# Layer 0's steps in a new order on three engines, with alternating score products and more idle products

**Trace summary.** How to read it: one execution, slowest core, us unless ns; L and a number is a source line. 1 busy time by engine, 2 the same in 40 slices (tenths; PEclk the granted TensorE clock), 3 DMA queues, 4 the chain that set the end, 5 groups by cost and what they waited for, 6 DMA issues and landing times.

```text
span 209.6 us, 3389 instructions; the slowest of 8 cores (202.9 to 209.6 us)
## 1 busy us (share of the span) xinstructions
PE 183.9 (88%) x1215; PEld 145.7 (70%) x1215; DVE 154.2 (74%) x349; ACT 106.0 (51%) x213; POOL 100.6 (48%) x154
## 2 busy tenths in 40 slices
PE   0489899999999999996899888999999889998492
PEld 0387878888798988875599667877776768855110
DVE  1558815599863679879483747999999999893953
ACT  0084715067815749223001373678989986778000
POOL 8013799104300230003942396007999998958700
PEclk9999999999859999999695899999999999999969
DMA  5997000000000000000000000000001992000004
GB/s 162 279 311 235 2 2 3 3 2 3 3 0 0 3 0 0 5 0 0 0 0 0 3 0 0 0 3 0 2 0 40 198 197 41 0 0 2 0 3 150
DMA packets 2467, 8.65 MB, mean 41 GB/s; under 512 B 361, under 2 KB 510, under 8 KB 2450
## 3 DMA queue, kind: packets, MB, share of 16 engines
q1 hardware_dynamic: 2450, 8.43, 15.1%
HBM read 5.17 MB, written 0.79 MB: 28 GB/s over the span
## 4 chain that ended last, share of the span: by engine, by line
PE 54%; DVE 14%; ACT 12%; issue 7%; DMA 7%; POOL 2%; SPq 2%; DVEq 0%; ACTq 0%; POOLq 0%
PE bank L573 46%; DMA wqkv_in<-in_wqkv 4%; DMA v_edges<-v_upper 3%; PE bank L650 3%; POOL image L557 2%; DVE hid_upper L1379 1%; PE bank L856 1%; DVE bst L1274 1%; ACT scores L1032 1%; PE bank L636 1%; PE bank L714 1%; DVE hid_lower L1381 1%; DVE w1s L1287 1%; DVE hp_vector L1595 1%; DVE hp_vector L1598 1%
## 5 line engine op out<-in xcount | busy, mean ns | idle before, releaser
L507 POOL TENSOR_TENSOR rs<-ve,neg_half 128x2 f32<-128x2 f32 x12 | 8.4, 697 | 31.1 <-DVE ve L1268 30.6
L573 PE MATMUL bank<-first_constants 128*128 128x128 f32 x62 | 10.5, 329 | 8.3 <-DMA first_constants<-in_first 8.3
L557 POOL TENSOR_TENSOR image<-image,h 128x512 f32<-128x512 f32 x8 | 10.3, 1323 | 13.9 <-ACT h L1143 13.9
L1508 DVE SCALAR_TENSOR_TENSOR bank<-vt_padded,first_constants,bank 128x512 f32<-128x512 f32 x23 | 15.6, 751 | 0.0
L564 POOL TENSOR_TENSOR hp_tail<-hp_tail,hp 128x512 f32<-128x512 f32 x11 | 14.4, 1309 | 1.6
L573 PEld LDWEIGHTS bank<-first_constants 128*128 128x128 f32 x62 | 9.3, 233 | 8.3 <-DMA first_constants<-in_first 8.3
L564 POOL TENSOR_TENSOR hp_tail<-hp_tail,h 128x512 f32<-128x512 f32 x10 | 13.5, 1354 | 3.3 <-ACT h L1172 2.1
L573 PE MATMUL bank<-v_edges,diag_hp_edges 128*128 128x512 f32 x48 | 14.5, 431 | 0.0
L516 POOL TENSOR_TENSOR diag_v<-first_constants,tap_weights 128x128 fp32r<-128x128 f32 x36 | 13.1, 402 | 0.0
L1063 ACT ACTIVATE hid<-bank,bias 128x512 f32<-128x512 f32 x12 | 7.9, 685 | 9.2 <-PE bank L573 9.2
L1487 DVE SCALAR_TENSOR_TENSOR image<-raw,first_constants,image 128x512 f32<-128x512 f32 x16 | 11.1, 759 | 0.0
(11 more groups left out here) (282 smaller groups left out, 555.3 us busy)
## 6 DMA issues: line engine op xcount, KB each, us to landing
late_constants<-in_late SPq DMA_DIRECT2D x1, 996.0 KB
w_in<-in_w SPq DMA_DIRECT2D x1, 768.0 KB, 10.6
wqkv_in<-in_wqkv SPq DMA_DIRECT2D x1, 704.0 KB, 9.0
wl_in<-in_wl SPq DMA_DIRECT2D x1, 640.0 KB, 13.8
v_edges<-v_upper SPq DMA_DIRECT2D x2, 315.0 KB, 5.5
v_edges<-v_lower SPq DMA_DIRECT2D x2, 315.0 KB, 6.6
v_edges<-v_upper SPq DMA_DIRECT2D x2, 288.0 KB, 3.6
v_edges<-v_lower SPq DMA_DIRECT2D x2, 288.0 KB, 5.8
```

The costliest lines, as they stand in the source:

```text
L507: chain.done(gp.tensor_tensor(rs[:, h, own], ve[:, h, own], neg_half[:, own], ALU.pow))
L557: gp.tensor_tensor(dst, dst, image(products[n % RING]), ALU.add).then_inc(taps_kq, 1)
L573: return pe.matmul(dst, lhsT, rhs, start=start, stop=stop, skip_group_check=True)
L1508: op = dve.scalar_tensor_tensor(dst, pix, w, acc, ALU.mult, ALU.add)
```

**Timings so far.**

| what | us |
|---|---|
| median of 2 timed runs | 215.28 (210.79 and 219.77) |
| profiled execution | 211.33 |
| its span, slowest core (core 2) | 209.6 |
| spans of the 8 cores | 202.9 to 209.6 |
| TensorE busy in the span | 183.9 (88%) |
| VectorE, ScalarE, GpSimd busy | 154.2, 106.0, 100.6 |
| TensorE busy from 24 to 40, 40 to 56, 56 to 66, 66 to 76, 76 to 96 us | 15.83, 15.55, 9.68, 10.00, 20.00 |
| VectorE busy in the same stretches | 6.39, 15.13, 4.30, 8.12, 16.37 |
| VectorE's cast of a `hid` tile (line 1379), the one at 96.96 us | 0.42 |

**Computes.**

```python
def _L0_conv_ref(x, qkv_w, ...):                 # windows 8x8, shift 4, 8 heads of 24
    win = layernorm(win, ln1_g, ln1_b)
    qkv = (win @ qkv_w + qkv_b).reshape(Bw, N, 3, HEADS, HEAD_DIM)
    ...
    attn = jax.nn.softmax(jnp.einsum('bhnd,bhmd->bhnm', q, k), axis=-1)
    out = jnp.einsum('bhnm,bhmd->bhnd', attn, v)
    out = out @ proj_w + proj_b
    ...
    xh = xh[:, :H, :W, :] + x_skip
    h = layernorm(xh, ln2_g, ln2_b)
    h = jax.nn.gelu(h @ mlp_w1 + mlp_b1, approximate=False) @ mlp_w2 + mlp_b2
    return jnp.transpose(h, (0, 3, 1, 2))
...
x = x + _L0_conv_ref(_gn(x), ...)
x = x + _L1_conv_ref(_gn(x), ...)
```

**Patch.** The three step lists of layer 0 get a new order. Among other moves: `bk` of half 0 runs ahead of `fold v`, `bk` of half 1 ahead of all `q` and `k`; VectorE's lower parts of `w1` and `wl` move from among its score steps to behind the first `O` steps; TensorE's `out 0 1` moves behind the last `hid`. The score products of two row groups are issued alternately, one product of each in turn, for four pairs. A ScalarE step `probe` applies a GELU to one column ahead of the first `hid`. GpSimd's clears wait for VectorE's last cast of `hid` rather than for ScalarE's last read. Idle products go from 4 to 10 and from 6 to 10 at the second group norm and at layer 1's first transposes, and 4 and 9 new ones stand ahead of the first `in` and `bk`.

```diff
@@ -80,7 +80,7 @@
 
 LOWER_AT = 2
 
-KEEP_CLOCK = {("gn", 0): 2, ("gn", 1): 4, ("in2", 0, 0): 6,
+KEEP_CLOCK = {("gn", 0): 2, ("in", 0, 0): 4, ("bk", 0, 0): 9, ("gn", 1): 10, ("in2", 0, 0): 10,
               ("bkl", 0, 0): 5, ("proj", Q0, 0): 6, ("proj", VT, 0): 8}
 EDGES_LATE = 8
 
@@ -103,31 +103,34 @@
 
 
 
-PE_STEPS = [("fold", "qk"), ("in", 0), ("in", 1), ("fold", "v"), ("bk", 0), ("fold", "w1", 0), ("q", 0, 1), ("q", 0, 0),
-            ("k", 0, 0), ("k", 0, 1), ("bk", 1), ("S", 0, 0), ("v", 0, 0), ("v", 0, 1), ("S", 0, 1), ("q", 1, 0),
-            ("k", 1, 0), ("k", 1, 1), ("S", 0, 3), ("S", 0, 2), ("PT", 0, 0), ("q", 1, 1), ("v", 1, 0), ("S", 1, 0),
-            ("v", 1, 1), ("PT", 0, 1), ("S", 1, 1), ("PT", 0, 3), ("PT", 0, 2), ("S", 1, 2), ("fold", "proj"), ("PT", 1, 0),
-            ("S", 1, 3), ("O", 0, 0), ("O", 0, 1), ("OT", 0, 0), ("PT", 1, 1), ("OT", 0, 1), ("PT", 1, 2), ("PT", 1, 3),
-            ("xh", 0, 0), ("xh", 0, 1), ("O", 1, 0), ("O", 1, 1), ("fold", "w1", 1), ("OT", 1, 0), ("bk2", 0), ("OT", 1, 1),
-            ("xh", 1, 0), ("xh", 1, 1), ("hid", 0, 0), ("hid", 0, 1), ("hid", 0, 2), ("hid", 0, 3), ("hid", 0, 4),
-            ("hid", 0, 5), ("bk2", 1), ("out", 0, 0), ("hid", 1, 0), ("hid", 1, 1), ("out", 0, 1), ("hid", 1, 2),
-            ("hid", 1, 3), ("hid", 1, 4), ("hid", 1, 5), ("out", 1, 1), ("out", 1, 0), ("fold", "wl")]
-ACT_STEPS = [("in", 0), ("bk", 0), ("in", 1), ("qk", 0), ("bk", 1), ("upper", "w1"), ("S", 0, 0), ("v", 0), ("qk", 1),
-             ("S", 0, 1), ("PT", 0, 0), ("S", 0, 2), ("S", 0, 3), ("v", 1), ("upper", "wl"), ("PT", 0, 3), ("S", 1, 0),
-             ("PT", 0, 1), ("S", 1, 1), ("PT", 0, 2), ("S", 1, 2), ("PT", 1, 0), ("PT", 1, 1), ("S", 1, 3), ("OT", 0, 0),
-             ("OT", 0, 1), ("PT", 1, 3), ("PT", 1, 2), ("xh", 0, 0), ("xh", 0, 1), ("OT", 1, 0), ("bk2", 0), ("OT", 1, 1),
-             ("hid", 0, 0), ("hid", 0, 1), ("hid", 0, 2), ("hid", 0, 3), ("xh", 1, 0), ("xh", 1, 1), ("hid", 0, 4),
-             ("hid", 0, 5), ("bk2", 1), ("hid", 1, 0), ("hid", 1, 1), ("hid", 1, 2), ("hid", 1, 3), ("hid", 1, 4),
-             ("hid", 1, 5)]
-DVE_STEPS = [("fold", "qk"), ("lower", "wq"), ("lower", "wk"), ("in", 0), ("in", 1), ("fold", "v"), ("bk", 0),
-             ("fold", "w1", 0), ("lower", "wv"), ("qk", 0), ("bk", 1), ("S", 0, 1), ("S", 0, 0), ("qk", 1), ("v", 0),
-             ("S", 0, 3), ("lower", "w1"), ("S", 0, 2), ("v", 1), ("S", 1, 0), ("S", 1, 1), ("lower", "wl"), ("S", 1, 2),
-             ("O", 0, 0), ("S", 1, 3), ("O", 0, 1), ("fold", "proj"), ("xh", 0, 0), ("xh", 0, 1), ("O", 1, 0),
-             ("fold", "w1", 1), ("O", 1, 1), ("bk2", 0), ("xh", 1, 0), ("xh", 1, 1), ("hid", 0, 0), ("hid", 0, 1),
+PE_STEPS = [("fold", "qk"), ("in", 0), ("in", 1), ("bk", 0), ("fold", "v"), ("fold", "w1", 0), ("bk", 1), ("k", 0, 0),
+            ("k", 0, 1), ("q", 0, 0), ("q", 0, 1), ("k", 1, 0), ("S", 0, 3), ("S", 0, 2), ("k", 1, 1), ("S", 0, 0),
+            ("S", 0, 1), ("v", 1, 1), ("q", 1, 0), ("q", 1, 1), ("v", 1, 0), ("v", 0, 1), ("S", 1, 2), ("S", 1, 0),
+            ("v", 0, 0), ("PT", 0, 0), ("PT", 0, 3), ("S", 1, 3), ("S", 1, 1), ("PT", 0, 2), ("PT", 0, 1),
+            ("fold", "proj"), ("O", 0, 1), ("O", 0, 0), ("PT", 1, 2), ("OT", 0, 1), ("OT", 0, 0), ("PT", 1, 0),
+            ("PT", 1, 3), ("xh", 0, 0), ("PT", 1, 1), ("xh", 0, 1), ("O", 1, 0), ("O", 1, 1), ("fold", "w1", 1),
+            ("OT", 1, 0), ("OT", 1, 1), ("bk2", 0), ("xh", 1, 0), ("xh", 1, 1), ("hid", 0, 0), ("hid", 0, 1),
+            ("hid", 0, 2), ("hid", 0, 3), ("hid", 0, 4), ("hid", 0, 5), ("bk2", 1), ("out", 0, 0), ("hid", 1, 0),
+            ("hid", 1, 1), ("hid", 1, 2), ("hid", 1, 3), ("hid", 1, 4), ("hid", 1, 5), ("out", 0, 1), ("out", 1, 1),
+            ("out", 1, 0), ("fold", "wl")]
+ACT_STEPS = [("in", 0), ("bk", 0), ("in", 1), ("bk", 1), ("upper", "w1"), ("qk", 0), ("upper", "wl"), ("S", 0, 3),
+             ("qk", 1), ("S", 0, 2), ("S", 0, 0), ("v", 1), ("S", 0, 1), ("v", 0), ("PT", 0, 0), ("PT", 0, 3),
+             ("PT", 0, 2), ("PT", 0, 1), ("S", 1, 1), ("S", 1, 0), ("S", 1, 2), ("S", 1, 3), ("PT", 1, 2),
+             ("OT", 0, 0), ("OT", 0, 1), ("PT", 1, 3), ("PT", 1, 0), ("PT", 1, 1), ("xh", 0, 0), ("xh", 0, 1),
+             ("OT", 1, 0), ("OT", 1, 1), ("bk2", 0), ("probe", 0), ("hid", 0, 0), ("xh", 1, 0), ("hid", 0, 1),
+             ("hid", 0, 2), ("hid", 0, 3), ("xh", 1, 1), ("hid", 0, 4), ("hid", 0, 5), ("bk2", 1), ("hid", 1, 0),
+             ("hid", 1, 1), ("hid", 1, 2), ("hid", 1, 3), ("hid", 1, 4), ("hid", 1, 5)]
+DVE_STEPS = [("fold", "qk"), ("lower", "wq"), ("lower", "wk"), ("in", 0), ("in", 1), ("bk", 0), ("fold", "w1", 0),
+             ("fold", "v"), ("bk", 1), ("qk", 0), ("lower", "wv"), ("S", 0, 3), ("qk", 1), ("S", 0, 0), ("S", 0, 2),
+             ("S", 0, 1), ("v", 1), ("v", 0), ("S", 1, 0), ("S", 1, 2), ("S", 1, 1), ("S", 1, 3), ("O", 0, 1),
+             ("O", 0, 0), ("fold", "proj"), ("lower", "w1"), ("xh", 0, 0), ("xh", 0, 1), ("O", 1, 0), ("O", 1, 1),
+             ("lower", "wl"), ("fold", "w1", 1), ("bk2", 0), ("xh", 1, 0), ("xh", 1, 1), ("hid", 0, 0), ("hid", 0, 1),
              ("hid", 0, 2), ("hid", 0, 3), ("hid", 0, 4), ("hid", 0, 5), ("bk2", 1), ("out", 0, 0), ("hid", 1, 0),
-             ("hid", 1, 1), ("out", 0, 1), ("hid", 1, 2), ("hid", 1, 3), ("hid", 1, 4), ("hid", 1, 5), ("out", 1, 1),
+             ("hid", 1, 1), ("hid", 1, 2), ("hid", 1, 3), ("hid", 1, 4), ("hid", 1, 5), ("out", 0, 1), ("out", 1, 1),
              ("out", 1, 0), ("fold", "wl")]
 
+S_PAIRS = {(0, 0): 1, (0, 3): 2, (1, 2): 0, (1, 3): 1}
+LAST_QKV = [step for step in PE_STEPS if step[0] in ("q", "k", "v")][-1]
 P_ORDER = {step[1:]: i + 1 for i, step in enumerate(s for s in ACT_STEPS if s[0] == "S")}
 UPPER_ORDER = LOWER_ORDER = ("wq", "wk", "wv", "w1", "wl")
 
@@ -243,6 +246,7 @@
         ve = sb("ve", [128, 2, BLK])
         nm = sb("nm", [128, 2, BLK])
         neg_half = sb("neg_half", [128, BLK])
+        table_probe = sb("table_probe", [128, 2])
         nb = sb("nb", [128, 2, BLK])
 
 
@@ -525,7 +529,7 @@
             diagonals(dv[:, :, 1], V_DWVT, 9, s_dv)
 
             gp.wait_ge(c_late, 16 * N_LATE)
-            ps.wait_full(gp, ("v", 1, 1))
+            ps.wait_full(gp, LAST_QKV)
             gp.tensor_copy(w2u[:, :, :], w2s[:, :, 0:C0]).then_inc(s_w2, 1)
             gp.tensor_copy(w2t[:, :, 0:C1], w2s[:, :, C0:C]).then_inc(s_w2, 1)
             gp.wait_ge(s_w2, 2)
@@ -534,7 +538,7 @@
             for h in HALVES:
                 layer_scales(6 + 2 * h, h)
 
-            ps.wait_taken(gp, ("hid", 1, 5))
+            gp.wait_ge(hidu_ready, 2 * MT)
             for buf in zeroed.values():
                 gp.memset(buf[:].bitcast(F32), 0.0).then_inc(s_zero1, 1)
             diagonals(dh, V_HP0, len(P_INNER), s_dh)
@@ -670,8 +674,7 @@
                     to_channels("bk", h, nrm, lambda j: ps.wait_taken(pe, ("in", h, j)))
                 if kind in ("q", "k"):
                     bank = claim(step)
-                    if h == 0:
-                        pe.wait_ge(s_split, split_at("w" + kind))
+                    pe.wait_ge(s_split, split_at("w" + kind))
                     for kt in range(2):
 
                         ps.wait_taken(pe, ("bk", h, kt))
@@ -679,8 +682,9 @@
                     upper_products(bank[:, :], w, cols, up0[:, h, :], both1[:, h, :])
                     lower_products(bank[:, :], w, cols, low0[:, h, :], both1[:, h, :]).then_inc(ps.filled(step), 1)
                 if kind == "v":
-                    if h == 0:
-                        pe.wait_ge(s_split, split_at("wv"))
+                    pe.wait_ge(s_split, split_at("wv"))
+                    for kt in range(2):
+                        ps.wait_taken(pe, ("bk", h, kt))
                     bank = ps.claim(pe, step)
                     for i in range(2):
                         t = slice((2 * step[2] + i) * 2 * WT, (2 * step[2] + i + 1) * 2 * WT)
@@ -691,20 +695,22 @@
                         mm(dst, low0[:, h, t], wv[:, 0, :], start=False, stop=False)
                         last = mm(dst, both1[:, h, t], wv[:, 2, :], start=False)
                     last.then_inc(ps.filled(step), 1)
-                if kind == "S":
+                if kind == "S" and step[1:] in S_PAIRS:
                     r = step[2]
-                    if r == 0:
+                    if step == next(s for s in PE_STEPS if s[:2] == ("S", h)):
                         for use in [(w, h, j) for w in "qk" for j in range(2)]:
                             ps.wait_taken(pe, use)
-                    bank = ps.claim(pe, step)
-                    rows = slice(32 * r, 32 * r + HD)
+                    pair = [(n, ps.claim(pe, ("S", h, n))) for n in (r, S_PAIRS[h, r])]
                     for wp in range(NWP):
                         for hh in range(2):
                             cols = slice((2 * wp + hh) * WT, (2 * wp + hh + 1) * WT)
                             for w in range(2):
```

(11 more changed lines are left out.)

**Outcome.** Change in run time: -3.8%.

The changed kernel takes 202.53 us (median of 11 runs, 201.68 to 203.29) against 210.8 us for the kernel before (median of 10); the ratio is 0.9617, with a 95% interval of 0.9585 to 0.965. The profiled execution took 202.1 us. Executions in which one die's cores lag at a lower granted clock, or which lie well above the fastest of the same kernel (219.77 us of the kernel before), are left out of the ratio, not of the medians.

What follows compares the result with a forecast made beforehand. TensorE, busy almost without a gap from 24 to 96 us, was taken as the bound. Gains of 3.5 + 3 + 3 less 1.5 give 8 us off 211.3, about 203.5 us, between 198.5 and 209.5.

Steps and rivals of the forecast that it cites:

- Early: Before about 31.6 us, idle products fill short waits and raise TensorE's clock 6 to 8 us earlier; 3.5 us gained.
- idle products would raise TensorE's clock early: Ahead of the first bk: clock up 6 to 8 us earlier, so work of about 8 us takes half.
- Middle: Attention of layer 0: earlier probabilities, a smaller clock dip and better overlap of row groups; 3 us gained together, new waits counted.
- that dip: First half's attention outputs at the lower clock, 3.66 us against the second's 2.07; it should shrink.
- VectorE's weight splits out of its full stretch: Middle: moving them out of VectorE's stretch, 15.13 of 16 us busy, brings the probabilities earlier; part of 3 us.
- Alternating row groups: Middle, score products: issued in turn, they may overlap better; part of the 3 us, no size of its own.
- End: Last cast of hid: late clears and a filler product remove TensorE's wait and the slow stretch after it; 3 us gained.
- The cast behind GpSimd's clears: At the end the last cast took 2.07 us beside the clears, 0.42 otherwise; TensorE waited 2.21 us for it.
- the `out 0 1` product as filler: At the end, together with clears behind the cast, it takes away TensorE's wait and the slow stretch; part of 3 us.
- Idle products at the second group norm: Six more there cost 1.5 to 2.9 us, part returned as faster transposes; counted as 1.5 us lost.

**Why the prediction came out right in sum and wrong in its terms.**

The prediction said 203.5 us, 8 us off the 211.3 of the profiled execution, and the kernel takes 202.53. The range, the direction and the size of the whole held. The terms did not: one gain was absent, two gains were larger than forecast, and so was the loss. That the errors cancelled is luck.

**The main cause** is the new order of the attention steps, together with the late clears, without which it gains next to nothing. The order, with its alternating scores, shortened the stretch from the first score product to the MLP on every core, from 38.2 us (40.60 on the slowest) to 31.8 to 33.8. The whole change with the clears put back to their old place took 209.16 us against 210.87, a ratio of 0.9963 whose interval (0.9914 to 1.0012) does not tell the two apart: on five cores the last cast of `hid` took 7.86 us beside GpSimd's clears, TensorE waited 4.9 us for it, and the MLP took 35.4 to 36.3 us instead of the 28.3 of the changed kernel. In that same execution the three cores whose cast took 2.5 to 3.5 us ended at 197.0 to 199.3 us, the five others at 202.5 to 206.7. Late clears without the order are worth something by themselves: in the old kernel they gave 208.29 us against 210.87 at the median, and 204.61 in the one run in which no core's span stood out, against 207.97 to 209.62 in such runs of the kernel before. Both together gave 202.53 against 210.8.

The Trainium skill, page "SBUF — State Buffer", section "SBUF: two separate sides", describes a port pair that GpSimd shares with some instructions of VectorE, an exclusive lock that whichever starts first holds for one instruction, while the other fully blocks. The traces agree that the cast is blocked (0.43 us alone, 7.86 beside the clears). In two points they differ, and the measurement decides: the blocked cast began 0.02 us ahead of the first clear by the profile, and it was held through a whole row of clears.

**Early: 3.5 us were forecast as gained, and none arrived.** The step that failed was that idle products would raise TensorE's clock early and that this work lay on the path to the MLP. On the slowest cores the first scores came 0.5 us later than before, with one `k` step of 1.2 us more ahead of them. The clock did rise for the first transposes (1.08 us instead of 1.94), but nine idle products delayed them by 1.75 us, and behind the folds of `wv` and `w1` (products of one column) the granted clock fell to the lower level again (0.62 on average from 26 to 30 us). Taking these idle products out moved the first scores 1.4 us later and the MLP's start not at all (67.0 against 67.1 us). What set the MLP's start was VectorE, which the prediction took to be relieved: its lower part of `wv`, moved behind `qk 0`, took 5.2 to 6.8 us beside GpSimd's diagonals. The MLP started 29.32 to 29.34 us after VectorE's first score reduction on every core, whenever the scores began. With that lower part moved ahead of the diagonals it took 0.74 us, the MLP began about 1 us sooner, and the kernel fell to 199.41 us.

**Middle: 3 us were forecast, and the gain was larger.** On the slowest core, first score to MLP went from 40.60 to 31.83 us. About 2.4 us of that is the lower clock around the first attention output. The prediction named that dip, but read it as a stage of the kernel; it was on one core of eight, the one that set the time. In none of the 56 core traces of kernels with the new order did it appear, and with only the clears moved one core of eight still had it. On the other seven cores the stretch was 38.2 us; with the new order and sequential scores it was 34.0. Of these 4.2 us, 1.2 is a `k` step that now stands ahead of the scores. Another 1.5 us is waits of TensorE that are gone: in the old order it waited 0.43 to 0.46 us for ScalarE's scores and 1.05 us for VectorE's scaled attention output on all seven, in the new one with sequential scores for nothing. Issuing two row groups in one step took the score products from 8.3 to 7.4 us even one after the other. The rest was not traced. The prediction's reason, VectorE's weight splits out of its full stretch, fits the waits that are gone, but it was not tried alone. Alternating row groups were a vague part of this term. They cut 64 products from 1.84 to 1.09 us, 3.0 us in all, but at the median they shortened the stretch by only 1.3 us, because VectorE was held: on core 0 TensorE waited 0.8 us for the lower part of `wv` and 1.3 us for scores. The changed kernel with sequential scores took 202.99 us, nearly the same; there the MLP began 1.9 us later, but five cores instead of one took the shorter time at the second group norm. On the slowest cores the three parts, 2.4, 4.2 and 2.2 us, make up the 8.8.

**End: 3 us were forecast; 4.1 us came on the slowest core and 1.6 to 4.2 on the others.** The cast behind GpSimd's clears was read rightly. The second reason given, the `out 0 1` product as filler, holds for about 3 us of cast: with filler and early clears TensorE did not wait on the core whose cast took 2.5 us, and waited 0.5 us for one of 3.5 and 4.9 us for one of 7.86. In the old order, without the filler, it waited 2.2 us for a cast of 2.07. So the filler covers a hold as long as the one that the prediction read, but in the new order the hold grew beyond it. With late clears in the old order TensorE still waited 0.5 us and the MLP took 29.3; with late clears in the new order there is no wait, and it takes 28.3.

**Idle products at the second group norm: 1.5 us were forecast as lost; they cost 2.7.** The mechanism was right and the size was not: six more products were priced, and ten were added, six at the group norm and four at the first transposes. Putting 4 and 6 back shortened the stretch from 17.8 to 15.1 us (medians of the cores) and the kernel to 199.65 us. Little came back as faster transposes: from layer 1's first transposes to its next ones it took 4.3 us, against 4.3 to 4.6 with 4 and 6. The products ran past their waits, on seven cores partly at the lower clock (0.57 on average from 98 to 106 us on the slowest). On the one core whose clock held, the stretch took 16.1 us, against 14.9 with 4 and 6 on cores whose clock held; so 1.2 us is the overrun and the rest the lower clock.

**Open:** with all 10 and 10 idle products in place, seven cores of the changed kernel took 17.75 to 18.75 us in that stretch and one 16.1. The same stretch took 16.1 us on five cores with sequential scores, on six without the early idle products, on six with the clears put back, and on all eight with the lower part of `wv` moved. What decides whether the clock falls there was not found, so the part of those gains that lies there is measured and not explained. Open too is why the cast was held 7.86 us in the new order and 1.08 to 2.08 us in the old one. In the old order it began 0.36 us behind the first clear on all eight cores, in the new one 0.02 us ahead of it; whether that decides it was not tried, and three cores with the same 0.02 us got through after 2.5 to 3.5.

**What to carry to other kernels.**

When the metric is the slowest of several cores, read a stage on all cores before pricing it: a slow stage on the page can be one core's accident, and an order that avoids it pays more than its busy time tells. Look for operations of VectorE that take several times their usual duration and end with a run of GpSimd instructions; try moving either one, and do not count on a gain in front of such a hold until it is gone: here the hold took back nearly all of one gain and more than half of another. Count every idle product that is added, price it at the lower clock, and set the sum against the wait that it fills; what overruns the wait delays the work behind it.

**What the runs showed of the hardware.**

- A 512-column cast on VectorE of 0.43 us took 1.08, 2.07, 2.5, 3.5 or 7.86 us beside the same row of GpSimd clears; the first two when it began 0.36 us behind the first clear, the others when it began 0.02 us ahead of it. A subtraction with two SBUF inputs beside the clears kept its 0.69 us.
- VectorE's lower part of `wv` took 3.5 to 6.9 us when it started 7 to 10 us into GpSimd's 12.9 us of diagonals, and ended 0.2 to 0.6 us behind them. In the kernel before, it started 2 us into the same diagonals and took 0.89 us on every core. Why it got through there was not tried.
- 64 score products of 24 rows by 64 columns took 1.84 us when each row group's products followed one another and 1.09 us when two row groups alternated. The Trainium skill, page "TensorE: Matmul & The Clock Gate", section "Part 3: Packing small matmuls — row/col tiling", says that a weight load overlaps a running product only when the row group differs; the two times agree with it.
